# A graph network kernel: ScalarE's pick operations parted, the b2 product moved within the slot sums, and the node update reordered

### What does this kernel compute?

```python
# x: (3125, 32); 103125 edges, sorted by dst; edge_attr: (103125, 32)
h = relu(layernorm(x))
out = h = relu(h @ lin0_w.T + lin0_b)
eh  = relu(edge_attr @ en1_w.T + en1_b)              # (E, 128)
w_e = (eh @ en2_w.T + en2_b).reshape(-1, 32, 32)     # one matrix per edge
for _ in range(6):
    msg = einsum('ei,eio->eo', out[src], w_e)
    m   = relu(segment_sum(msg, dst, num_segments=3125) + conv_bias)
    # GRU cell
    r = sigmoid(ir + hr); z = sigmoid(iz + hz); n = tanh(inn + r * hn)
    out = h = (1 - z) * n + z * h
return x + out
```

### What was edited?

Three orders of work are changed, and no operation is added or dropped. ScalarE's distance operation moves from behind the seventh copy of a batch to ahead of the sixth (in the first step too). The product with b2, until now the last of the slot sums, is issued ahead of the seventeenth of the 32 products with w2. In the node update, TensorE, ScalarE and VectorE no longer take one group after the other, but an order written out by hand in which the sums, transposes and products of later groups come ahead of the rest of earlier ones.

```diff
--- before.py
+++ after.py
@@ -70,7 +70,7 @@
 LO_CH = 13
 PICK_ROWS = BATCHES + 2
 SLOT_FILL = ZERO // (TB * P // D) * (TB * P // D)
-assert BATCHES * TB == TILES and ITERS * 2 == BATCHES and ITERS > CH
+assert GROUPS == 7 and BATCHES * TB == TILES and ITERS * 2 == BATCHES and ITERS > CH
 
 
 def chunks(g):
@@ -582,14 +582,38 @@
                     .then_inc(mht_ready, 1)
 
             def gates_out(rounds, steps):
-                for g in range(GROUPS):
-                    transposed(g, rounds)
+
+                def sigmoid(g):
                     act.wait_ge(node_made, rounds * GROUPS + (g + 1))
                     gp = node_ps[g % 2][:, :].rearrange("p (c f) -> p c f", f=4 * D)
                     nc.scalar.activation(gates[:, chunks(g), :], gp[:, 0:group_size(g), 0:2 * D], ACT.Sigmoid)\
                         .then_inc(rz_ready, 1)
+
+                def tanh(g):
                     act.wait_ge(pre_ready, steps * GROUPS + (g + 1))
                     nc.scalar.activation(cand2[:, chunks(g), :], cand[:, chunks(g), :], ACT.Tanh).then_inc(n_ready, 1)
+
+                transposed(0, rounds)
+                transposed(1, rounds)
+                sigmoid(0)
+                transposed(2, rounds)
+                tanh(0)
+                sigmoid(1)
+                tanh(1)
+                sigmoid(2)
+                transposed(3, rounds)
+                tanh(2)
+                sigmoid(3)
+                transposed(4, rounds)
+                tanh(3)
+                sigmoid(4)
+                transposed(5, rounds)
+                tanh(4)
+                transposed(6, rounds)
+                sigmoid(5)
+                tanh(5)
+                sigmoid(6)
+                tanh(6)
 
             first_features(0)
 
@@ -634,12 +658,15 @@
             nc.scalar.preload_act_table(ACT.Sigmoid)
             relu(0, 0, range(4))
 
-            def picks(n, u, k, loads):
+            def distances(u, loads):
 
                 act.wait_ge(lo_in[u], loads)
-                act.wait_ge(cand_made, k)
                 nc.scalar.activation(lo_now[u][:, :, :], lo_now[u][:, :, :], ACT.Abs, bias=part_neg[:, :])\
                     .then_inc(pick_dist, 1)
+
+            def picks(n, u, k):
+
+                act.wait_ge(cand_made, k)
                 act.wait_ge(pick_dist, n - 1)
                 nc.scalar.activation(pick[u][:, :, :], lo_now[u][:, :, :], ACT.Relu, bias=ones_col[:, :], scale=-1.0)\
                     .then_inc(pick_ready, 1)
@@ -679,10 +706,11 @@
                     g_out(n, u, 4)
                     xs_out(n, u)
                     stage_mask(u, n + 2)
+                    distances(u, j * 16 + 32)
                     g_out(n, u, 5)
                     relu(n + 1, 1 - u, (3,))
                     g_out(n, u, 6)
-                    picks(n + 2, u, fetched(n, NPE - 1, True), j * 16 + 32)
+                    picks(n + 2, u, fetched(n, NPE - 1, True))
                 sum_out(j)
 
             def turn(s, j, follows):
@@ -698,9 +726,10 @@
                     g_out(n, u, 4)
                     xs_out(n, u)
                     stage_mask(u, j * 2 + u + 2)
+                    distances(u, (m + 2) * 16)
                     g_out(n, u, 5)
                     g_out(n, u, 6)
-                    picks(n + 2, u, fetched(n, NPE - 1, False), (m + 2) * 16)
+                    picks(n + 2, u, fetched(n, NPE - 1, False))
                 sum_out(m)
 
             first_turn(0, False)
@@ -954,30 +983,45 @@
                     stage(1 - u, bass.ds(batch * NPE, NPE), bass.ds(batch * ROWS, ROWS))
 
             def update(rounds, steps, loaded, base, parts=True):
-                for g in range(GROUPS + 1):
-                    if g < GROUPS:
-
-                        k = group_size(g)
-                        dve.wait_ge(agg_in[g], loaded(k))
-                        a = agg[:, chunks(g), :]
-                        link(nc.vector.tensor_tensor(a, a, conv_sb[:, :].unsqueeze(1).broadcast_to([P, k, D]),
-                                                     ALU.add), base)
-                        nc.vector.tensor_scalar_max(mh[:, chunks(g), 0:D], a, 0.0).then_inc(m_ready, 1)
-                    if g > 0:
-
-                        q = g - 1
-                        k = group_size(q)
-                        c1, c2 = cand[:, chunks(q), :], cand2[:, chunks(q), :]
-                        dve.wait_ge(rz_ready, steps * GROUPS + (q + 1))
-                        gp = node_ps[q % 2][:, :].rearrange("p (c f) -> p c f", f=4 * D)
-                        link(nc.vector.tensor_tensor(c1, gates[:, chunks(q), 0:D], gp[:, 0:k, 3 * D:4 * D],
-                                                     ALU.mult), base)
-                        nc.vector.tensor_tensor(c1, c1, gp[:, 0:k, 2 * D:3 * D], ALU.add).then_inc(pre_ready, 1)
-
-                        dve.wait_ge(n_ready, steps * GROUPS + (q + 1))
-                        link(nc.vector.tensor_tensor(c1, mh[:, chunks(q), D:2 * D], c2, ALU.subtract), base)
-                        link(nc.vector.tensor_tensor(c1, c1, gates[:, chunks(q), D:2 * D], ALU.mult), base)
-                        nc.vector.tensor_tensor(mh[:, chunks(q), D:2 * D], c1, c2, ALU.add).then_inc(h_ready, 1)
+
+                def sums(g):
+
+                    k = group_size(g)
+                    dve.wait_ge(agg_in[g], loaded(k))
+                    a = agg[:, chunks(g), :]
+                    link(nc.vector.tensor_tensor(a, a, conv_sb[:, :].unsqueeze(1).broadcast_to([P, k, D]),
+                                                 ALU.add), base)
+                    nc.vector.tensor_scalar_max(mh[:, chunks(g), 0:D], a, 0.0).then_inc(m_ready, 1)
+
+                def state(q):
+
+                    k = group_size(q)
+                    c1, c2 = cand[:, chunks(q), :], cand2[:, chunks(q), :]
+                    dve.wait_ge(rz_ready, steps * GROUPS + (q + 1))
+                    gp = node_ps[q % 2][:, :].rearrange("p (c f) -> p c f", f=4 * D)
+                    link(nc.vector.tensor_tensor(c1, gates[:, chunks(q), 0:D], gp[:, 0:k, 3 * D:4 * D],
+                                                 ALU.mult), base)
+                    nc.vector.tensor_tensor(c1, c1, gp[:, 0:k, 2 * D:3 * D], ALU.add).then_inc(pre_ready, 1)
+
+                    dve.wait_ge(n_ready, steps * GROUPS + (q + 1))
+                    link(nc.vector.tensor_tensor(c1, mh[:, chunks(q), D:2 * D], c2, ALU.subtract), base)
+                    link(nc.vector.tensor_tensor(c1, c1, gates[:, chunks(q), D:2 * D], ALU.mult), base)
+                    nc.vector.tensor_tensor(mh[:, chunks(q), D:2 * D], c1, c2, ALU.add).then_inc(h_ready, 1)
+
+                sums(0)
+                sums(1)
+                sums(2)
+                state(0)
+                sums(3)
+                state(1)
+                state(2)
+                sums(4)
+                state(3)
+                sums(5)
+                sums(6)
+                state(4)
+                state(5)
+                state(6)
                 if parts:
                     dve.wait_ge(h_ready, rounds * GROUPS + GROUPS)
                     split(base)
@@ -1152,12 +1196,30 @@
                     products(g, rounds * GROUPS, w_lin_sb)
 
             def gate_products(rounds, steps):
-                for g in range(GROUPS):
+
+                def features(g):
                     transposes(g, rounds * GROUPS, rounds * GROUPS + (g + 1))
+
+                def gate(g):
                     if g >= 2:
 
                         pe.wait_ge(pre_ready, steps * GROUPS + (g - 1))
                     products(g, rounds * GROUPS, w_gru_sb)
+
+                features(0)
+                features(1)
+                gate(0)
+                features(2)
+                gate(1)
+                gate(2)
+                features(3)
+                gate(3)
+                features(4)
+                gate(4)
+                features(5)
+                features(6)
+                gate(5)
+                gate(6)
 
 
             pe.wait_ge(dst_ready, 1)
@@ -1247,11 +1309,13 @@
                 pe.wait_ge(xs_ready, n + 2)
                 for i in range(D):
                     q = i % 4
-                    nc.tensor.matmul(sum_ps[q * D:(q + 1) * D, :], w2_sb[:, i, :],
-                                     g_sb[:, i, :, :].rearrange("k t r -> k (t r)"),
-                                     start=(i < 4), stop=(i >= D - 4 and q > 0), tile_position=(0, q * D))
-                nc.tensor.matmul(sum_ps[0:D, :], b2_sb[:, :], xs_t[:, :], start=False, stop=True,
-                                 tile_position=(0, 0)).then_inc(sum_made, 1)
+                    if i == D // 2:
+                        nc.tensor.matmul(sum_ps[0:D, :], b2_sb[:, :], xs_t[:, :], start=False, stop=False,
+                                         tile_position=(0, 0))
+                    last = nc.tensor.matmul(sum_ps[q * D:(q + 1) * D, :], w2_sb[:, i, :],
```

(3 more changed lines are left out.)

### Where does the old version spend its time?

How to read it: one execution, slowest core, us unless ns; L and a number is a source line. 1 busy time by engine, 2 the same in 40 slices (tenths; PEclk the granted TensorE clock), 3 DMA queues, 4 the chain that set the end, 5 groups by cost and what they waited for, 6 DMA issues and landing times.

```text
span 4657.9 us, 119743 instructions
## 1 busy us (share of the span) xinstructions
PE 4343.1 (93%) x40243; PEld 3897.9 (84%) x40243; DVE 3377.5 (73%) x5560; ACT 2655.7 (57%) x5233; POOL 3397.6 (73%) x3573
## 2 busy tenths in 40 slices
PE   7999999699999989999979999988999997999997
PEld 6999999588888878888868888877888886888886
DVE  7777775477777767777757777767777775777775
ACT  3666666355555545555545555554555554555554
POOL 5777777477777767777767777767777776777775
PEclk8999999799999989999989999999999998999998
DMA  4444444244444434444434444433444443444443
GB/s 108 116 120 116 118 117 117 70 110 116 113 110 113 105 85 110 116 112 110 113 79 110 110 117 112 110 90 101 111 110 113 115 111 80 112 110 110 115 113 74
DMA packets 339907, 500.50 MB, mean 107 GB/s; under 512 B 135899, under 2 KB 289309, under 8 KB 339881
## 3 DMA queue, kind: packets, MB, share of 16 engines
q1 hardware_dynamic: 189566, 436.55, 32.8%
q0 software_dynamic: 113920, 58.55, 8.8%
q10 hardware_dynamic: 36394, 5.07, 0.6%
HBM read 437.75 MB, written 62.13 MB: 107 GB/s over the span
## 4 chain that ended last, share of the span: by engine, by line
PE 78%; issue 7%; ACT 7%; POOL 4%; DVE 2%; DMA 1%; ACTq 0%; POOLq 0%; DVEq 0%
PE g_ps L1216 34%; PE cand_ps L1200 11%; PE slot_bank L1250 10%; PE eh_ps L1200 9%; PE slot_bank L1233 7%; PE eh_ps L1182 4%; ACT lo_now L641 4%; POOL xg L488 3%; ACT g_sb L629 2%; PE cand_ps L1134 1%; PE slot_bank L1253 1%; PE slot_bank L1260 1%; DMA xg<-node_table,idx_now 1%; POOL agg L502 0%; DVE xm L887 0%
## 5 line engine op out<-in xcount | busy, mean ns | idle before, releaser
L488 POOL DMA_INDIRECT xg<-node_table,idx_now x3410 | 3249.6, 953 | 1155.3 <-issue 1133.6
L1216 PE MATMUL g_ps<-xm,eh 128*128 128x224 f32 x9672 | 2198.1, 362 | 165.9 <-ACT g_sb L629 133.8
L629 ACT COPY g_sb<-g_ps 128x448 f32<-128x448 f32 (+1 forms) x2604 | 1309.0, 522 | 1446.4 <-PE g_ps L1216 1437.0
L1216 PEld LDWEIGHTS g_ps<-xm,eh 128*128 128x128 f32 x9672 | 1738.9, 190 | 331.7 <-ACT g_sb L629 222.6
L887 DVE TENSOR_TENSOR xm<-xg,mask_bank 128x1344 f32<-128x1344 f32 x744 | 1240.4, 1667 | 143.3 <-DMA xg<-node_table,idx_now 130.5
L906 DVE TENSOR_TENSOR kept<-cand_ps,chunk_mask 128x416 f32<-128x416 f32 x806 | 471.5, 589 | 646.1 <-PE cand_ps L1200 635.7
L1200 PE MATMUL cand_ps<-h_parts,pick 128*128 128x416 f32 (+1 forms) x3224 | 815.0, 378 | 14.6 <-DVE pick L864 12.5
L911 DVE TENSOR_REDUCE xg<-kept 128x64 f32<-128x832 f32 (+1 forms) x744 | 732.0, 984 | 25.3
L1200 PEld LDWEIGHTS cand_ps<-h_parts,pick 128*128 128x128 f32 x3224 | 586.4, 190 | 24.8 <-DVE h_parts L853 12.7
L1200 PE MATMUL eh_ps<-h_parts,pick 128*128 128x416 f32 (+1 forms) x2480 | 560.5, 368 | 22.8 <-DVE h_parts L853 22.8
L906 DVE TENSOR_TENSOR kept<-eh_ps,chunk_mask 128x416 f32<-128x416 f32 x620 | 363.8, 591 | 207.8 <-PE eh_ps L1200 181.0
(11 more groups left out here) (145 smaller groups left out, 1746.4 us busy)
## 6 DMA issues: line engine op xcount, KB each, us to landing
eh<-eh_rows SPq DMA_DIRECT2D x311, 832.0 KB
lo_now<-lo_rows SPq DMA_DIRECT2D x374, 256.0 KB
xg<-node_table,idx_now POOLq DMA_INDIRECT x3410
eh_rows<-eh SPq DMA_DIRECT2D x63, 832.0 KB, 3.6
attr<-attr_t SPq DMA_DIRECT2D x63, 214.5 KB
slot_rows<-slot_sb ACTq DMA_DIRECT2D x186, 22.8 KB
node_table<-mh SPq DMA_DIRECT2D x42, 64.0 KB
agg<-slot_rows,row_idx POOLq DMA_INDIRECT x150, 2.4
```

What stands on the lines that cost most here:

```text
L488: pool.indirect_dma_start(xg[u][:, t, :], None, table, bass.IndirectOffsetOnAxis(ap=idx_now[u][:, t:t + 1], axis=0))\
L629: nc.scalar.copy(g_sb[:, :, t:t + k, :], g_ps[q % G_BANKS][:, 0:k * TC].rearrange("k (t i r) -> k i t r", i=D, r=SLOTS))\
L1216: last = nc.tensor.matmul(g_ps[q % G_BANKS][:, (t % 2) * TC:(t % 2 + 1) * TC], eh[u][:, t * K:(t + 1) * K], xm[u][:, t, :, :].rearrange("p ...
```

### How long did it take before?

| what | value |
|---|---|
| time, median of 3 runs | 4660.54 us (4659.48 to 4661.64) |
| the profiled execution: time, span | 4659.74 us, 4657.9 us |
| TensorE matmuls (PE) busy | 4343.1 us (93%) |
| GpSimd (POOL) busy | 3397.6 us (73%) |
| VectorE (DVE), ScalarE (ACT) busy | 3377.5 us (73%), 2655.7 us (57%) |
| edge products (PE L1216), idle before them for ScalarE's copies | 133.8 us |
| edge gathers (POOL L488), count, mean of one | 3410, 953 ns |

### What happened to the run time?

Run time went down by 0.68%.

The changed kernel takes 4630.14 us (median of 6 runs, 4624.33 to 4631.26) against 4660.62 us for the kernel before (6 runs): a ratio of 0.9932, 95% interval 0.9919 to 0.9945, or 30.5 us less. The prediction was 4629 us.

The account below looks back on a forecast made before the run. GpSimd's gathers, 22.5 us against 22.68 an iteration, were taken to bound the gain: 5.5 to 6 us saved per step, 28 us in five steps, plus about 3 us in the first, so 4629 us, 8 times in 10 between 4615 and 4644.

Parts of the forecast that it names:

- TensorE's stall would not come through: Steps 2 to 6: the 0.88 us stall goes (136 us), but TensorE gains only about 0.2 us an iteration before awaiting gathers.
- The floor of a step: Step's end: last slot gather, landing, last groups' update and table store leave 11 to 12 us of the 17.26 us wait.
- The first step: First step: about 3 us saved; it is not short of gathers but shows no such stall.
- just fits: ScalarE before the sixth copy: the distance operation (1.17 us) goes into the 1.29 us gap.
- strongest way to a slower kernel: Distance operation overruns its gap or b2 product breaks slot sums' overlap: 3 us a step, 4675 us; slower has chance 0.04.
- The b2 product: Slot sums: issuing the b2 product earlier counts as zero, since it is issued either way.
- the 5.5 to 6 us each of the forecast: Later steps: 5.5 to 6 us saved per step from GpSimd's wait at the step's end, 28 us in five steps.

### Why was the prediction right?

**The main cause.** In steps 2 to 6 the kernel was already close to the pace of GpSimd's gathers. A step needs 558 row gathers and 25 slot gathers, about 1.25 us each; one follows the other for some 730 us, and nearly all the spare time was one wait of 16.3 to 17.3 us at the end of each step. The change won mainly what could be cut from that wait: it is now 10.9 to 11.5 us. The new order of the node update is enough for that: with that order alone the kernel took 4630.27 us against 4658.66 us (0.9939, interval 0.9922 to 0.9955), as much as the whole change (0.9932, 0.9919 to 0.9945).

**TensorE's stall would not come through.** Right. The forecast was that the stall for ScalarE's copies (0.88 us in each of 155 iterations, 136 us) would go and that TensorE would then wait for gathers. In the trace after, the copies hold up no edge product any more, and VectorE waits 559.4 us for gathered rows in place of 130.5 us. In the middle of step 3 an iteration takes 22.5 us on average, as long as its 18 gathers, where it took 22.68 us. With ScalarE's two pick operations parted and nothing else changed the kernel took 4636.69 us, 22 us less than before. That gathers hold the rest is shown by taking them away: with one of the nine row gathers of each batch left out of both kernels, the change was worth 167.9 us (4650.99 to 4483.05 us, one run each) and the iteration fell from 22.69 to 21.70 us.

**The two parts do not add up.** The parted picks alone won 22.0 us, the update's order alone 28.4 us, and all together 30.5 us, because both draw on the same wait. The picks bring TensorE's last product forward against the gathers, the update's order shortens what follows it, and either ends at the last slot gather. With the update's order alone the sums of the last group already waited 0.88 us for their rows. In the whole change the update started still earlier, 16.6 us ahead of the last slot gather (2381.97 - 2365.40) where it was 11.9 us, and mostly waited longer: at the end of step 3 it lasted 25.9 us against 21.5 us with the update's order alone. That the whole change and the update's order alone come out equal (4630.14 and 4630.27 us) doesn't mean that the picks do nothing. In the profiled executions they and the b2 product make steps 2 to 6 shorter by 7.5 us more, of which some 4 us are left, by an estimate, when each execution is set against its median, and the first step takes 3 us of that back.

**The floor of a step.** Right in size. The prediction added the landing of the last gather (2.4 us), the last groups' update (6 us) and the table store (2.5 us), and left 11 to 12 us of the 17.26 us; the waits measured 10.9 to 11.5 us. The terms hold one by one at the end of step 3: from the start of the last slot gather it is 2.82 us to the sums on its rows (2381.97 to 2384.79), 6.47 us more to the last state (2391.26) and 2.57 us more to the next row gather (2393.83). The gather's own 0.94 us are part of the first.

**The first step.** Wrong, and with the wrong sign. The prediction gave it 3 us of gain from the update, and it lost 3.1 us: its successor's first gather came at 914.09 in place of 911.00 us. The step at fault is that the distance operation "just fits" ScalarE's gap ahead of the sixth copy: that gap of 1.29 us was read from a later step. In the first step ScalarE also makes the edge features, and there the gap is 0.56 us, while the operation takes 1.14 us (L629 and L653 the copy, L664 the distance; timelines of the first step before and after):

```profile
431.60 0.54 ACT L629 COPY g_sb<-g_ps 128x448 f32<-128x448 f32 x1 [0.56 <-PE g_ps L1216]
```

```profile
432.61 1.14 ACT L664 ACTIVATE lo_now<-lo_now,part_neg 128x1024 bf16<-128x1024 bf16 x1
...
434.85 0.68 PEld L1278 LDWEIGHTS g_ps<-xm,eh 128*128 128x128 f32 x4 [0.17 <-ACT g_sb L653]
```

So the last copy of the batch comes late, and TensorE's weight load for the next batch's first product waits 0.17 us for its bank. An iteration of that step grew from 25.70 to 25.81 us, which is 3.3 us over 30 iterations. That the operation overruns its gap was the prediction's own strongest way to a slower kernel; it happened, but only in this step. From the first iteration's copy of its slot sums to the next step's first gather it is 823.4 us before, 827.0 with the picks alone, 823.3 with the update's order alone and 826.3 with the whole change; so the picks cost 3.0 to 3.6 us and the update gives 0.1 to 0.7. As for the update in that step, its slot gathers start only when the sums are there, and from the first of them to the next step's first row gather it is 42.7 us before (868.30 to 911.00) and 42.1 us after (872.03 to 914.09). The 25 gathers take 31 us of it, so the update has little to win there.

**The b2 product.** Issuing it amid the slot sums was counted as zero, and the trace agrees: from the first slot sum to the next edge product it is 2.90 us before (418.77 to 421.67) and 2.89 us after (420.44 to 423.33). No run had it as the only change.

**Why the total still fitted.** It came within 1 us of 4629 us partly by luck, because two errors cancelled. The first step was 6 us worse than forecast. The later steps won more than the 5.5 to 6 us each of the forecast, 6.6 to 9.1 in the profiled executions, and some 6.7 on average when the profiled execution is set against the median. Of that, 0.6 to 3.1 us a step are not the wait: a step less its wait took 729.4 to 731.8 us before and 728.4 to 728.8 us after. The picks alone show the same 728.0 to 728.7, the update alone 729.4 to 729.8. In the gathers' rows this is time in gathers that last longer than 0.94 us and in gaps longer than 0.30 us: before, 12 to 21 of a step's 583 gathers took over 0.97 us, after, 8 to 12. Why fewer of them do so stays open.

### What carries over to other kernels?

Before summing the stalls of the engine that sets the pace, work out for the next engine how long its own work lasts at its own pitch, issue gaps included: here 728 us of 746, and that bounded a gain of over 136 us to 30. When two parts of a change shorten the same wait, they are not paid in full twice (22.0 and 28.4 us alone, 30.5 together); run each alone before crediting either, and one with the suspected limit lowered to see what the rest is worth. A gap read in one stage doesn't hold for another that does more work on the same engine: 1.29 us in the later steps was 0.56 us in the first.

### What did the runs show of the hardware that was not expected?

GpSimd reads as 73% busy on both pages, and yet its gathers bounded the gain. A gather shows 0.94 us of work, but each is followed by 0.30 us that counts as idle, so the pitch is 1.25 us and over a step the engine was within 2.5% of full (728 of 746 us). The Trainium skill ("Perfetto Trace Analysis", Identifying the Most-Contended Engine) takes the occupancy of GpSimd as a fair measure of how close it is to its roofline. The traces here differ: by occupancy it had a quarter of its time to spare, and in steps 2 to 6 it had 2.5%.

GpSimd's busy time fell by 19.7 us with the change. Of that, 14.0 us lie in the first step (635.7 to 621.7 us), and they are no part of the gain; the other 5.7 us lie in steps 2 to 6, where the gathers set the pace, and are. In 25 iterations of the first step of the kernel before, one gather starts during a VectorE pass over 806 columns, a SCALAR_TENSOR_TENSOR. It starts 0.18 to 0.78 us into the pass, and each of the 25 ends 0.81 to 0.83 us after the pass does, so that most take 1.6 to 1.7 us in place of 0.94. In the changed kernel the same pass (L1047) is there 25 times too, but only three gathers start 0.13 us or more into it, and these three also end 0.81 to 0.82 us after it. Most start just ahead of it and take 0.94 us. One of each (timelines before and after):

```profile
311.68 1.06 DVE L1003 SCALAR_TENSOR_TENSOR junk<-iota_f,tile_b,first_b 128x806 f32<-128x806 f32 x1
311.88 1.68 POOL L488 DMA_INDIRECT xg<-node_table,idx_now  x1 [0.30 <-issue]
```

```profile
415.84 0.94 POOL L488 DMA_INDIRECT xg<-node_table,idx_now  x1 [0.30 <-issue]
416.02 1.06 DVE L1047 SCALAR_TENSOR_TENSOR junk<-iota_f,tile_b,first_b 128x806 f32<-128x806 f32 x1
```

So a gather that starts well inside this pass finishes only once the pass is over, and one that starts just ahead of it isn't held up. With the picks parted hardly any starts inside it, and the first step was slower all the same, since GpSimd waits there for others. The Trainium skill ("SBUF — State Buffer", SBUF: two separate sides, on VectorE blocking DMAs that GpSimd issues) says that some VectorE operations lock GpSimd out of the port that it writes its descriptors through. A gather that ends a fixed time after the pass would fit that; that the port is what this pass holds, no run here shows.
